# A recurrence stage of a four-stage block: its output taken relative to the preceding running maximum

## The edit

The running maximum pp is kept. One difference, dk = key + exp(decay) - preceding pp, takes the place of four: both decays come from it as exp(-relu(dk)) and exp(-relu(-dk)). The output is formed relative to the preceding maximum, so the state enters the numerator and the denominator with factor one, and the new key enters with e_in = exp(u + key - preceding pp), held under exp(E_TOP). Keys and values are read where the products left them, in PSUM; the values have two banks, and one copy of them is made for GpSimd. The receptance is limited and exponentiated in PSUM on ScalarE. The layer norm behind the recurrence moves from VectorE to ScalarE; the router takes its gain and bias folded into its weights, so it no longer waits for ei on GpSimd. ei_shift is gone: four DMAs per chunk write the shifted rows from ei. All engines run 20 unrolled steps where they ran 22, partly in a loop, and a release of the stage's semaphores and a barrier follow the stage. The core of the diff:

```diff
+            nc.gpsimd.tensor_tensor(e_room[:], wexp[:], u_c, ALU.subtract)
+            pool.drain()
+            nc.gpsimd.tensor_scalar(e_room[:], e_room[:], E_TOP, None, ALU.add)
...
+    for n in range(G):
+        sp.wait_ge(po_ei, n + 1)
+        sp.dma_start(rows_e[n * P:(n + 1) * P, D:2 * D], ei[:, n % 2]).then_inc(ei_out[n % 2], 16)
+        for j in range(BG):
+            r = n * P + j * S
+            sp.dma_start(rows_e[r + 1:r + S, 0:D], ei[j * S:j * S + S - 1, n % 2]).then_inc(ei_out[n % 2], 16)
...
+    def rstd3(n):
+        r = rs3[:, n % 2]
+        pool.wait_ge(dv_mv, n + 1)
+        need(pool, ac_z3, n - 1)
+        nc.gpsimd.tensor_scalar(r[:, 0:1], mv3[:, n % 2, 1:2], EPS, None, ALU.add)
+        pool.drain()
+        nc.gpsimd.tensor_tensor(r[:, 1:2], r[:, 0:1], eps_pow[:], ALU.pow)
+        pool.drain()
+        nc.gpsimd.tensor_scalar(r[:, 2:3], mv3[:, n % 2, 0:1], -1.0, r[:, 1:2], ALU.mult, ALU.mult).then_inc(po_r3, 1)
+    def numerator(n):
+        pool.wait_ge(dv_ev, n + 1)
+        nc.gpsimd.tensor_tensor(num[:, n % 2], num[:, n % 2], aa[:, n % 2, 0:D], ALU.add).then_inc(po_num, 1)
+    def normed(n):
+        pool.wait_ge(ac_z3, n + 1)
+        need(pool, ei_out[n % 2], n // 2 * OUT_PER)
+        nc.gpsimd.tensor_tensor(ei[:, n % 2], z3[:, n % 2], g2, ALU.mult)
+        pool.drain()
+        nc.gpsimd.tensor_tensor(ei[:, n % 2], ei[:, n % 2], b2, ALU.add).then_inc(po_ei, 1)
+    def new_value(n):
+        pool.wait_ge(ac_eb, n + 1)
+        pool.wait_ge(ac_v, n + 1)
+        need(pool, dv_aa, n - 1)
+        nc.gpsimd.tensor_tensor(evb[:, n % 2], e2b[:, n % 2], v_sb[:, n % 2], ALU.mult).then_inc(po_evb, 1)
+    for s in range(G + 5):
+        b, w, g = live(s - 1), live(s - 2), live(s - 4)
+        if g is not None:
+            rstd3(g)
+        if w is not None:
+            numerator(w)
+        if g is not None:
+            normed(g)
+        if b is not None:
+            new_value(b)
...
+    def keys(n):
+        pe.wait_ge(ac_xn, n + 1)
+        need(pe, dv_dk, n)
+        product(n, 0, bK).then_inc(pe_k, 1)
+    def values(n):
+        need(pe, dv_ev, n - 1)
+        product(n, 1, bV[n % 2]).then_inc(pe_v, 1)
+    def receptance(n):
+        need(pe, dv_den2, n)
+        product(n, 2, bR).then_inc(pe_r, 1)
...
+    turned(0)
+    for s in range(1, G + 5):
+        a, b, x, g = live(s), live(s - 1), live(s - 3), live(s - 4)
+        if b is not None:
+            keys(b)
+        if g is not None:
+            normed_T(g)
+        if x is not None:
+            project(x)
+        if a is not None:
+            turned(a)
+        if b is not None:
+            values(b)
+            receptance(b)
+        if g is not None:
+            router(g)
...
+    def norm_out(n):
+        act.wait_ge(po_r3, n + 1)
+        need(act, pe_e, n - 1)
+        need(act, po_ei, n - 1)
+        nc.scalar.activation(z3[:, n % 2], a_x2[:, n], ACT.Identity, bias=rs3[:, n % 2, 2:3],
+                             scale=rs3[:, n % 2, 1:2]).then_inc(ac_z3, 1)
...
+    def exponents(n):
+        act.wait_ge(dv_dk, n + 1)
+        need(act, dv_aa, n - 1)
+        nc.scalar.activation(e1b[:, n % 2], dk[:, n % 2], ACT.Relu)
+        nc.scalar.activation(e2b[:, n % 2], dk[:, n % 2], ACT.Relu, scale=-1.0)
+        act.drain()
+        nc.scalar.activation(e1b[:, n % 2], e1b[:, n % 2], ACT.Exp, scale=-1.0)
+        nc.scalar.activation(e2b[:, n % 2], e2b[:, n % 2], ACT.Exp, scale=-1.0).then_inc(ac_eb, 1)
+        need(act, dv_den, n - 1)
+        for k in range(KD):
+            nc.scalar.activation(e_in[:, n % 2, k * P:(k + 1) * P], dk[:, n % 2, k * P:(k + 1) * P],
+                                 ACT.Relu, bias=e_room[:, k:k + 1], scale=-1.0)
+        act.drain()
+        nc.scalar.activation(e_in[:, n % 2], e_in[:, n % 2], ACT.Exp, bias=e_top[:], scale=-1.0).then_inc(ac_e, 1)
+    def value(n):
+        act.wait_ge(pe_v, n + 1)
+        need(act, po_evb, n - 1)
+        nc.scalar.activation(v_sb[:, n % 2], bV[n % 2][:, 0:D], ACT.Copy).then_inc(ac_v, 1)
+    def gate_exp(n):
+        act.wait_ge(pe_r, n + 1)
+        nc.scalar.activation(bR[:, 0:D], bR[:, 0:D], ACT.Relu, bias=r_low[:])
+        act.drain()
+        nc.scalar.activation(bR[:, 0:D], bR[:, 0:D], ACT.Exp, bias=r_low[:], scale=-1.0).then_inc(ac_er, 1)
+    copy_in(0)
+    scaled_in(0)
+    copy_in(1)
+    for s in range(1, G + 5):
+        a, b, g = live(s), live(s - 1), live(s - 4)
+        if g is not None:
+            norm_out(g)
+            norm_T(g)
+        if a is not None:
+            scaled_in(a)
+        if b is not None:
+            exponents(b)
+            value(b)
+        if live(s + 1) is not None:
+            copy_in(s + 1)
+        if b is not None:
+            gate_exp(b)
...
-            nc.vector.tensor_tensor_scan(line(pp, w), w_pad[:].rearrange("p k j s -> p (k j s)"),
-                                         line(kp, w), NEG, ALU.add, ALU.max).then_inc(dv_pp, 1)
...
-            nc.vector.tensor_tensor_scan(line(bb, v), line(e1b, v), line(e2b, v), 0.0, ALU.mult, ALU.add)
...
-            nc.vector.tensor_tensor_scan(line(aa, v), line(e1b, v), line(evb, v), 0.0, ALU.mult,
-                                         ALU.add).then_inc(dv_scan, 1)
...
-            nc.vector.tensor_scalar(z3[:, d.slot], a_x2[:, d.n], mv3[:, d.slot, 0:1], rs3[:, d.slot],
...
-            nc.vector.tensor_tensor(seqs(d1, w), before(pp, w), body_of(pp, w), ALU.subtract).then_inc(dv_d1, 1)
...
-                last = nc.vector.scalar_tensor_tensor(
-                    qq[:, w.slot, k * P:(k + 1) * P].rearrange("p (j s) -> p j s", s=S),
-                    kp[:, w.slot, k, :, 1:SP1], u_c[:, k:k + 1], pp[:, w.slot, k, :, 0:S], ALU.add, ALU.max)
...
-            nc.vector.tensor_tensor(seqs(d3, w), before(pp, w), seqs(qq, w), ALU.subtract).then_inc(dv_d3, 1)
...
-            nc.vector.tensor_tensor(e1bb[:, v.slot], e1bb[:, v.slot], e2[:, v.slot], ALU.add)
...
-            nc.vector.scalar_tensor_tensor(e1bb[:, v.slot], er[:, v.slot], 1.0, e1bb[:, v.slot], ALU.add, ALU.mult)
...
-            nc.vector.reciprocal(e1bb[:, v.slot], e1bb[:, v.slot])
...
-            nc.vector.tensor_scalar(r_lim[:, b.slot], bR[:, 0:KD * P], -R_LOW, None, ALU.max).then_inc(dv_r, 1)
...
+    def running_max(n):
+        dve.wait_ge(pe_k, n + 1)
+        nc.vector.tensor_tensor_scan(pp[:, n % 2], w_tab[:].rearrange("p k t -> p (k t)"), bK[:, 0:D],
+                                     NEG, ALU.add, ALU.max)
+    def key_rise(n):
+        need(dve, ac_e, n - 1)
+        for k in range(KD):
+            h = slice(k * P, (k + 1) * P)
+            last = nc.vector.scalar_tensor_tensor(of_seq(dk[:, n % 2, h])[:, :, 1:S], of_seq(bK[:, h])[:, :, 1:S],
+                                                  wexp[:, k:k + 1], of_seq(pp[:, n % 2, h])[:, :, 0:S - 1],
+                                                  ALU.add, ALU.subtract)
+        last.then_inc(dv_dk, 1)
+    def weight_sum(n):
+        dve.wait_ge(ac_eb, n + 1)
+        nc.vector.tensor_tensor_scan(bb[:, n % 2, 1:D + 1], e1b[:, n % 2], e2b[:, n % 2], 0.0, ALU.mult, ALU.add)
+    def value_sum(n):
+        dve.wait_ge(po_evb, n + 1)
+        need(dve, po_num, n - 1)
+        nc.vector.tensor_tensor_scan(aa[:, n % 2, 1:D + 1], e1b[:, n % 2], evb[:, n % 2], 0.0,
+                                     ALU.mult, ALU.add).then_inc(dv_aa, 1)
+    def new_value(n):
+        dve.wait_ge(ac_e, n + 1)
+        nc.vector.tensor_tensor(num[:, n % 2], e_in[:, n % 2], bV[n % 2][:, 0:D], ALU.mult).then_inc(dv_ev, 1)
+    def denominator(n):
+        nc.vector.tensor_tensor(den[:, n % 2], e_in[:, n % 2], bb[:, n % 2, 0:D], ALU.add).then_inc(dv_den, 1)
+    def gated(n):
+        dve.wait_ge(ac_er, n + 1)
+        nc.vector.scalar_tensor_tensor(den[:, n % 2], bR[:, 0:D], 1.0, den[:, n % 2],
+                                       ALU.add, ALU.mult).then_inc(dv_den2, 1)
+        dve.drain()
+        nc.vector.reciprocal(den[:, n % 2], den[:, n % 2])
+    def quotient(n):
+        dve.wait_ge(po_num, n + 1)
+        need(dve, pe_x, n - 1)
+        nc.vector.tensor_tensor(rw[:, n % 2], num[:, n % 2], den[:, n % 2], ALU.mult).then_inc(dv_rw, 1)
...
+    for s in range(1, G + 5):
+        b, w, x, g = live(s - 1), live(s - 2), live(s - 3), live(s - 4)
+        if w is not None:
+            weight_sum(w)
+            value_sum(w)
+            new_value(w)
             dve.drain()
+            denominator(w)
+        if b is not None:
+            running_max(b)
             dve.drain()
+            key_rise(b)
+        elif w is not None:
             dve.drain()
+        if w is not None:
+            gated(w)
+        if x is not None:
+            residual(x)
             dve.drain()
+            stats(x)
+        if w is not None:
+            if x is None:
+                dve.drain()
+            quotient(w)
+        if x is not None:
             dve.drain()
+            moments(x)
+        if g is not None:
+            router(g)
```

(181 more changed lines are left out.)

203 lines of the change are left out of this document (33 added, 170 removed).

## The computation

```python
xn = _ln(x, ln1_g, ln1_b)
xx = _shift(xn)
xk = xn * tm_mu_k + xx * (1.0 - tm_mu_k)     # xv, xr alike
...
k = xk @ Wk
v = xv @ Wv
r = jax.nn.sigmoid(xr @ Wr)
w = -jnp.exp(time_decay)
u = time_first
def step(carry, kv_t):
    aa, bb, pp = carry
    kt, vt = kv_t
    qq = jnp.maximum(pp, u + kt)
    e1 = jnp.exp(pp - qq)
    e2 = jnp.exp(u + kt - qq)
    wkv_t = (e1 * aa + e2 * vt) / (e1 * bb + e2)
    qq2 = jnp.maximum(pp + w, kt)
    e1b = jnp.exp(pp + w - qq2)
    e2b = jnp.exp(kt - qq2)
    return ((e1b * aa + e2b * vt, e1b * bb + e2b, qq2), wkv_t)
...
x = x + r * wkv @ Wo
ei = _ln(x, ln2_g, ln2_b)
probs = jax.nn.softmax(ei @ router_w, axis=-1)
```

## Where the time went without the edit

| What | Value |
|---|---|
| Time, median of 3 runs | 1066.73 us (1066.15 to 1067.6) |
| The profiled execution | 1065.21 us, its span 1063.5 us |
| TensorE busy | 904.8 us (85%) |
| VectorE busy | 483.2 us (45%) |
| GpSimd busy | 347.7 us (33%) |
| ScalarE busy | 282.3 us (27%) |
| First matmul of the time-mix stage | 158.8 us from the span's start |
| Last logits of the stage copied | 354.5 us |

### Its profile

The page is one execution under the profiler, slowest core; times in us unless marked ns, Lnnn a source line. Parts: engine busy times, 40 slices in busy tenths (PEclk is TensorE's granted clock), DMA queues, the critical chain, the costliest instruction groups (busy, mean ns, idle before and its releaser), DMA issues. The chain is left out here.

```text
span 1063.5 us, 20237 instructions
## 1 busy us (share of the span) xinstructions
PE 904.8 (85%) x6690; PEld 818.2 (77%) x6691; DVE 483.2 (45%) x1173; ACT 282.3 (27%) x648; POOL 347.7 (33%) x585
## 2 busy tenths in 40 slices
PE   6899969877773239999999599997799999999994
PEld 4566649766762139999998599996689999999994
DVE  2345435999999645555554333334411111111113
ACT  1233324344432015454543111111011111111110
POOL 1664543767767422332320422222110100100005
PEclk8999989899895559999999799999899999999998
DMA  9888819100000025222221111101099898899815
GB/s 347 290 280 301 274 45 378 25 31 20 25 26 30 20 80 164 84 80 82 82 81 43 57 40 31 45 30 39 29 337 336 297 323 312 323 307 321 314 52 163
DMA packets 98094, 163.37 MB, mean 154 GB/s; under 512 B 10313, under 2 KB 76362, under 8 KB 95850
## 3 DMA queue, kind: packets, MB, share of 16 engines
q1 hardware_dynamic: 85730, 120.84, 32.7%
q0 software_dynamic: 6528, 19.54, 7.1%
q10 hardware_dynamic: 5776, 22.22, 5.2%
HBM read 146.06 MB, written 16.52 MB: 153 GB/s over the span
## 5 line engine op out<-in xcount | busy, mean ns | idle before, releaser
L1280 PEld LDWEIGHTS bank<-zT_f,we 128*128 128x128 f32 x1472 | 167.8, 192 | 2.5 <-issue 0.7
L1280 PE MATMUL bank<-zT_f,we 128*128 128x128 f32 x1472 | 168.3, 276 | 0.8 <-ACT zT_f L1568 0.5
L1297 DVE TENSOR_TENSOR hT_f<-bank,act_g 128x512 f32<-128x512 f32 x78 | 53.8, 691 | 229.2 <-PE bank L1280 209.5
L1289 ACT ACTIVATE act_g<-bank 128x512 f32<-128x512 f32 x78 | 46.6, 597 | 322.0 <-PE bank L1280 322.0
L1280 PE MATMUL bank<-zT_c,a_x 128*128 128x128 f32 x1024 | 122.0, 282 | 0.3 <-PEq L952 0.3
L1280 PEld LDWEIGHTS bank<-zT_c,a_x 128*128 128x128 f32 x1024 | 119.8, 198 | 0.8 <-issue 0.7
L736 PE MATMUL bank<-xn,mixed_w 128*128 128x128 f32 x768 | 100.8, 294 | 5.4 <-DVE r_lim L893 4.5
L736 PEld LDWEIGHTS bank<-xn,mixed_w 128*128 128x128 f32 x768 | 98.6, 209 | 7.5 <-DVE r_lim L893 5.3
L1304 PE MATMUL bank<-we,hT_f 128*128 128x256 f32 x368 | 83.2, 380 | 0.0
L1157 PE MATMUL bank<-xk,wk_e 128*128 128x128 f32 x624 | 77.4, 278 | 0.3 <-DVE hT L1219 0.2
L1157 PEld LDWEIGHTS bank<-xk,wk_e 128*128 128x128 f32 x624 | 74.0, 195 | 0.9 <-DVE xr L1211 0.5
(11 more groups left out here) (229 smaller groups left out, 1405.9 us busy)
## 6 DMA issues: line engine op xcount, KB each, us to landing
we<-in_W_dram SPq DMA_DIRECT2D x69, 1024.0 KB, 7.3
ctx_sb<-in_ctx_n_dram ACTq DMA_DIRECT2D x16, 1152.0 KB, 7.3
kT<-in_ctx_t_dram SPq DMA_DIRECT2D x16, 1028.0 KB, 8.9
rows_y<-y SPq DMA_DIRECT2D x39, 128.0 KB
ewk_sb<-in_eWk_dram SPq DMA_DIRECT2D x1, 4096.0 KB, 14.1
ewv_sb<-in_eWv_dram SPq DMA_DIRECT2D x1, 4096.0 KB
rows_f<-yr ACTq DMA_DIRECT2D x23, 128.0 KB, 6.0
ewr_sb<-in_eWr_dram SPq DMA_DIRECT2D x1, 2048.0 KB, 19.1
```

Source lines behind the costliest of these rows:

```text
L1280: last = nc.tensor.matmul(bank[half][:, f * P:(f + 1) * P], w12[:, i, k, col0:col0 + P], zT[:, k], start=k == 0, stop=k == KD - 1)
L1289: nc.scalar.activation(act_g[:, half], bU[half][:], ACT.Gelu).then_inc(self.ac_g, 1)
L1297: nc.vector.tensor_tensor(hT[:, parity, half * HH:(half + 1) * HH].rearrange("p f t -> p (f t)"), bG[half][:], act_g[:, half], ALU.mult).t ...
```

## A guess before measuring

The prediction took VectorE to bound the time-mix stage. 30 us from shorter steps plus about 6 from start and tail, less 2 to 3 given back, made 33 us saved: 1034 us, 8 times in 10 between 1018 and 1051.

## On the chip

Run time went down by 2.8%.

The changed kernel takes 1035.5 us in the median (1033.49 to 1038.77, 4 runs) where the kernel before takes 1066.44 us: a ratio of 0.9717, with a 95% interval from 0.9685 to 0.9749. The profiled execution has a span of 1031.3 us against 1063.5 us. The 32.2 us between the two spans lie in the time-mix stage; the places are read from the starts of VectorE's instructions in the two timelines.

What follows compares the result with a forecast made beforehand.

Steps and rivals of the forecast that it cites:

- a loop that it named without adding it up: Time-mix step: moments, reciprocal root on GpSimd, normalisation on ScalarE, transpose, projection, next input, decays, value sum; step taken as 9.0 us.
- The other two terms of the sum: Outside the steady steps: start and tail shorter by about 6 us; barrier, semaphore release and row DMAs giving back 2 to 3.
- VectorE bounded the stage before, and taking operations from it is the gain: Time-mix stage: VectorE, busy 71.21 of 76.59 us, sets the step of 10.94 us; 1.9 us less over 16 steps saves 30.
- VectorE would be relieved by 1.4 to 1.9 us a step, up to 1 more if GpSimd's relief quickens it, and want 8 to 9: Time-mix step: VectorE loses 3.0 us and a normalisation of about 0.4, gains two operations (about 1.0) and a product (0.43 to 0.93).
- TensorE would want 8.06 us a step: Time-mix step: TensorE keeps its 24 products and so its busy time of 8.06 us a step.
- A new loop closes around TensorE, and the step is taken as 9.0: Time-mix step: a loop from moments through root, normalisation, TensorE and decays to the value sum; step 9.0 us, 1.9 less.
- Fewer steps and an earlier router shorten start and tail by 6 us: Start and tail of the stage: two steps fewer and a router not waiting for ei save about 6 us.
- Barrier, semaphore release and four more row DMAs give back 2 to 3 us: Time-mix stage: the added barrier and semaphore release, and four more row DMAs per chunk, cost 2 to 3 us.
- The way to a slower end, ScalarE's waits lined up to a step of 11.5 us: Time-mix step: ScalarE's some 14 ordered operations wait in series, kernel 1075 us; slower by over 0.2% was given 0.06.

## Looking back

### Why the prediction was right, and which of its terms were not

The forecast was 1034 us, between 1018 and 1051; measured were 1035.5. The cause is the one that was forecast, but part of the closeness is luck. The step came out near the 9.0 us that was forecast although VectorE and TensorE each want less than the forecast gave them, because a loop that it named without adding it up took 8.86. The other two terms of the sum were both too small, with opposite signs, and nearly cancelled.

- **VectorE bounded the stage before, and taking operations from it is the gain: right, and the main cause of the measured outcome.** The kernel before, with only two maxima and a difference left out on VectorE, took 1041.05 us, 0.9775 of its time, against 0.9717 for the whole change. With three products left out on GpSimd alone it took 1065.29 us, no difference. The step fell from 11.08 to 8.86 us, and 30.5 us came from the 15 intervals between the first and the last scan, of which the first grew, from 5.5 to 7.3 us. The forecast had 30, from 1.9 us a step over 16 steps; it read the step before as 10.94 us, from a stretch that ends 1.0 us short of seven steps.
- **VectorE would be relieved by 1.4 to 1.9 us a step, up to 1 more if GpSimd's relief quickens it, and want 8 to 9: too little.** It was relieved by 3.4 us, from 10.3 to 6.9 busy, and wants 7.5 with its gaps. The two operations of the new difference were taken at the size of the maxima qq, 0.55 us each, and take 0.34; the product with the values, forecast at 0.43 to 0.93, takes 0.39. Operations that stayed gained about 1 us more, as much as the forecast allowed for: in seven steps the value scan fell from 1.17 to 0.66 us on average, the denominator's sum from 0.94 to 0.42 and the gating, one of whose operands now comes from PSUM, from 0.78 to 0.41, while the scan of the weights rose from 0.68 to 1.04. The amount of GpSimd's work is not what did it: with three of its products left out of the kernel before, the value scan still took 1.17 us and the denominator's sum 0.90. What GpSimd starts at the same time fits: in the changed kernel the sum takes 0.42 us in the 12 chunks where no large GpSimd operation starts with it, and 0.91 or more in the other 4.
- **TensorE would want 8.06 us a step: 7.3 measured.** The instructions are as many (421 and 420 in seven steps). Its granted clock was 0.91 of full speed in the seven steps of the kernel before, a mean of its two levels (1.2 and 2.4 GHz), with waits of up to 4.0 us in front of the input's transpose; it is 1.00, the upper level, in those of the changed kernel, where no wait of TensorE is longer than 2.0. One of its instructions of the three products takes 277 ns on average there, where it took 297.
- **A new loop closes around TensorE, and the step is taken as 9.0: right in kind, 8.86 measured, but one link was another.** With one more VectorE operation of 0.44 us per step the kernel takes 1035.88 us, so VectorE no longer sets the step. The forecast had the loop close through VectorE's value sum and the moments, and took 9.0, the top of VectorE's range, without adding up the loop. In the trace it closes through GpSimd's order: the reciprocal root stands behind the product with the values, 2.1 us after the moments are ready. Neither change of order that was tried takes TensorE's stall away. With the root put ahead of that product the step grows to 9.43 us and the kernel takes 1044.06. With the next chunk's input turned and scaled ahead of the normalised rows the step is 8.71 us and the kernel takes 1032.52. Each opened one loop and met another wait.
- **Fewer steps and an earlier router shorten start and tail by 6 us: 8.9 measured**, 4.4 ahead of the first scan, which before stood behind the limit on the receptance and so behind all three products, and now waits for the keys alone, and 4.5 behind the last.
- **Barrier, semaphore release and four more row DMAs give back 2 to 3 us: this step failed, 7.7 measured.** The DMAs were not priced by their shape. Each of the four writes 31 rows, and at the end of the stage they move 24 GB/s where the two 128-row DMAs of before had bursts over 200. With one 128-row DMA in the place of the four the gap in front of routing falls from 8.2 to 2.7 us and the kernel takes 1029.32 us: 5.5 us are the DMAs', and the 2.2 that stay are what the forecast gave to all of it.
- **The way to a slower end, ScalarE's waits lined up to a step of 11.5 us, did not come.** They did line up, as the loop above, but at 8.86 us.

The sum of the terms: 30.5 + 8.9 - 7.7 is 31.7 us, and 0.5 from the rest of the kernel gives the 32.2 us between the spans. The forecast had 30 + 6 - 3.

With the two maxima and the difference left out of the kernel before, 1.75 us of the 1.82 us that they had held came back in each step in the middle of the stage.

### What to carry to other kernels

When the limiting engine of a software pipeline is relieved, the next bound need not be another engine's busy time. Here these were 7.3 us for TensorE and 7.5 for VectorE, and the step was 8.86, set by a loop through several engines' fixed orders; the place to look for it was the one idle gap of the engine that was otherwise full. Before an order is moved to open one loop, look for the wait that comes next: of two such moves here one gained 3 us and one lost 9. Rows that a barrier waits for should be written in a shape that spreads over the DMA engines, above all the last ones of a stage: here that was worth 5.5 us.

### What the runs showed of the hardware

**A DMA of 31 rows is slow.** The DMA view of the end of the changed kernel (300 to 324 us in 40 slices: GB/s; then issues, KB each), and of the kernel with 128-row DMAs (300 to 319 us), where the DMAs land in 1.8 us:

```profile
GB/s 24 24 24 17 0 63 164 14 12 20 22 24 24 24 24 41 212 24 15 19 19 24 24 24 24 157 96 24 22 24 22 24 26 24 24 24 9 0 0 0
...
rows_e<-ei SPq DMA_DIRECT2D x3, 128.0 KB
rows_e<-ei SPq DMA_DIRECT2D x12, 31.0 KB
```

```profile
GB/s 0 0 0 0 0 0 0 160 267 125 0 0 0 0 0 0 0 0 0 0 224 267 60 0 0 0 0 0 0 0 0 0 170 265 117 0 0 0 0 0
...
rows_e<-ei SPq DMA_DIRECT2D x6, 128.0 KB, 1.8
```

The short bursts in the first are the 128-row DMAs; behind each the four of 31 rows move 24 GB/s, at which 124 KB take about 5 us. While only they run, the 16 DMA engines are busy for 0.06 of the time on average, which is one of the 16; the last two numbers of this stretch are that share and the GB/s:

```profile
318.00:322.00 4.00, 0.00 (x0) 0.00 (x0) 0.00 (x0) 0.00 (x0) 0.00 (x0) 0.50 0.06 23
```

The Trainium skill has this rule (DMA: Bandwidth & Descriptors, "Why a DMA increments its semaphore by 16 and not by 1"): a DMA runs on the largest number of engines, up to 16, that divides the slowest dimension of both its access patterns. By it 31 rows use one engine and 128 rows use 16. The trace agrees: one engine's share and 24 GB/s, against up to 267 GB/s.

**The gating, with one operand in PSUM, was not slowed by GpSimd.** It is a scalar_tensor_tensor of 128x256 in both kernels. Before, with both operands in SBUF, it took 0.78 us; after, with the receptance in PSUM, 0.41, although GpSimd's first product for ei runs at the same time:

```profile
257.53 0.73 POOL L694 TENSOR_TENSOR ei<-z,late 128x256 f32<-128x256 f32 x1
...
257.87 0.41 DVE L902 SCALAR_TENSOR_TENSOR den<-bank,den 128x256 f32<-128x256 f32 x1
```

The denominator's sum, with both operands in SBUF, shows the other case in the changed kernel: 0.93 us beside GpSimd's sum for the numerator, and 0.42 where that starts only 0.5 us later. Of its 16 executions the 4 in which the two start together take 0.91 to 0.99 us, and the other 12 take 0.42 or 0.43:

```profile
256.26 0.42 DVE L898 TENSOR_TENSOR den<-e_in,bb 128x256 f32<-128x256 f32 x1
...
256.78 0.72 POOL L689 TENSOR_TENSOR num<-num,aa 128x256 f32<-128x256 f32 x1
...
265.44 0.93 DVE L898 TENSOR_TENSOR den<-e_in,bb 128x256 f32<-128x256 f32 x1 [0.44 <-issue]
265.45 0.64 POOL L689 TENSOR_TENSOR num<-num,aa 128x256 f32<-128x256 f32 x1
```

The Trainium skill says so too (SBUF — State Buffer, "Who interferes with whom"): a VectorE instruction with two SBUF inputs contends with a GpSimd instruction that reads SBUF, one with at most one such input, outside the modes that use two ports, does not. These rows agree with it.
